# Attention of a two-layer decoder as eight pipelined jobs, with the maxima taken off the queries in PSUM

## The chip, the cores and the metric

One core of one Trainium2 chip. The metric is the device time of one execution, in microseconds, the median of the runs shown.

## The reference, cut

Six sublayers with residual and layernorm after each, on 8 batches of 128 tokens of width 128, with a context of 77 tokens per batch. The change touches the first two:

```python
    def _L0_attn_ref(x, Wq, Wk, Wv):                # 16 heads of width 8
        q, k, v = (x @ W.T for each)
        energy = jnp.einsum('bqhd,bkhd->bhqk', q, k)
        attn = jax.nn.softmax(energy / jnp.sqrt(jnp.float32(D)), axis=-1)      # D = 128
        out = jnp.einsum('bhqk,bkhd->bqhd', attn, v).reshape(B, S, D)
    def _L0_xattn_ref(q, k, v, Wq, bq, Wk, bk, Wv, bv, Wo, bo):      # q from x, k and v from the context
        scores = jnp.einsum('bhqd,bhkd->bhqk', qh, kh) / np.sqrt(D_HIDDEN)     # D_HIDDEN = 8
        scores = jax.nn.softmax(scores, axis=-1)
        attn = jnp.einsum('bhqk,bhkd->bhqd', scores, vh)
        return jnp.einsum('bsd,de->bse', concat, Wo) + bo
    x = _layernorm(x + _L0_attn_ref(x, ...))
    x = _layernorm(x + _L0_xattn_ref(x, ctx, ctx, ...))
```

Behind them come a router with two of eight experts (capacity 256), a windowed attention with the best 32 of 64 keys, a plain attention on the context and a quantised feed-forward layer. They stay as they are.

## The kernel before

Every engine has its own program, and the programs meet at counting semaphores. The batches go in pairs (`u` = 0 to 3, `p` = 0, 1 within a pair), and one pair's self attention or cross attention is a `Share`. `rounds` (L382) runs five rounds: self of pair 0 alone, three rounds in a loop with self of pair t+1 beside cross of pair t, and cross of pair 3 alone. Each engine has an `attention_round` (PE L765, ACT L1149, DVE L1474, POOL L493) that writes its order within a round out by hand. The order in it is strict: an instruction that waits holds all behind it.

The steps for one pair, with a step per batch:

- PE projects keys and queries in fp32 (`project`, L680), four matmuls per batch and kind, each into one of four column groups of a PSUM bank, heads spread over rows in groups of 32. The projection is then kept as two bf16 parts. ACT copies the high part (`keep_high`, L1127 and L1130), and the low part is a subtraction by DVE (`split_self`, L1373) for self. For cross, DVE adds the bias first (`add_bias`, L1380), ACT takes the high part and POOL subtracts (L498). Values go the same way (L690 to L693, L1136, L1387).
- PE multiplies queries by keys (`max_scores`, L708), only to find each row's maximum: DVE reduces four banks, one per head row j (`row_maxes`, L1394), into column 24 of each group of 32 in `maxes`. PE turns `maxes` by a matmul with the identity (`turn_maxes`, L719) into the share's own bank, and DVE subtracts this bank from the queries (`lower_queries`, L1402), so that the next scores come out with the maximum already taken off.
- PE multiplies keys by queries (`exp_scores`, L734) into banks 0 to 3, ACT takes the exponential (L1146), POOL (j = 0, 1: L490) and DVE (j = 2, 3: L1409) subtract the high half from it for the low part, and PE weighs the values with both parts (`weigh`, L748 to L751: 64 matmuls of 9 columns per batch). The ninth column is the sum of the row.
- DVE divides (L1419, L1426). Self adds x and takes statistics, POOL raises to the power -0.5 (L482) and DVE applies the layernorm (L1365). Cross turns its result (L757), ACT copies it (L1113), PE projects it (`output_projection`, L762 and L763), then residual and layernorm. POOL copies the result to `x2_all` (L511), from which it is stored.

Of the eight PSUM banks four (0 to 3) serve both kinds of scores. Self owns 4 and 5, cross 6 and 7, and self's keys borrow 6 and 7.

SP issues all loads in order. The first part of the packed weights (641.5 KB) and the second (776 KB, with cross weights) come before the first instruction of PE's round, which waits for `wa2_loaded`; inputs of the next pair are loaded in the loop as their buffers come free.

## Time and profile before

| what | us |
|---|---|
| median of 3 runs (lowest, highest) | 456.91 (456.37, 457.36) |
| the profiled execution's own time | 457.7 |
| its span, first to last instruction | 455.9 |
| busy in the span: PE, DVE, ACT, POOL | 291.5, 320.1, 168.7, 185.9 |
| attention's part of the span | 10.5 to 176.1 |
| chain that ended last: DVE, PE, issue, POOL, ACT | 39%, 30%, 13%, 8%, 4% |

### The profile page before, as it was taken

To read this page: it belongs to the slowest core of one execution; us is meant where nothing else is said; L and a number is where in the kernel's file an instruction comes from. 1 tells how busy PE (TensorE), PEld (TensorE's weight loads), DVE (VectorE), ACT (ScalarE), POOL (GpSimd) and SP (SyncE) were. 2 spreads that over 40 slices of the span, in tenths; PEclk is the share of its full clock that TensorE was granted. 3 is DMA by queue.
4 is the path that set the end of the run, shared out by engine and by line. 5 is a ranking of instruction groups with operands and counts; after the bars stand their busy time and mean duration, and the time that the engine had idled before them with its cause. 6 is when DMAs were issued, how large, how long until landed. Compare 5 with 4: busy or idle time off the path is not lost.

```text
span 455.9 us, 10401 instructions
## 1 busy us (share of the span) xinstructions
PE 291.5 (64%) x3613; PEld 235.3 (52%) x3613; DVE 320.1 (70%) x1383; ACT 168.7 (37%) x316; POOL 185.9 (41%) x256
## 2 busy tenths in 40 slices
PE   0579599779868658269950576377866786575322
PEld 0458378559646546149850254356754575464001
DVE  0678777886886573875006546999999999636685
ACT  0334352253443331023320257356655564122341
POOL 5041372364344541077750414556655555101001
PEclk9958656755955755569995658666777665565555
DMA  7700000100010000024612000000000000000001
GB/s 282 241 14 12 20 4 13 30 12 12 0 30 0 23 1 24 1 57 143 185 61 93 0 1 3 1 2 2 1 0 0 0 0 1 0 1 0 1 0 46
DMA packets 13616, 15.01 MB, mean 33 GB/s; under 512 B 3663, under 2 KB 10425, under 8 KB 13459
## 3 DMA queue, kind: packets, MB, share of 16 engines
q1 hardware_dynamic: 12563, 12.75, 8.9%
q0 software_dynamic: 1024, 1.89, 1.4%
q8 instruction: 16, 0.26, 0.2%
q14 instruction: 13, 0.11, 0.1%
HBM read 11.18 MB, written 3.67 MB: 33 GB/s over the span
## 4 chain that ended last, share of the span: by engine, by line
DVE 39%; PE 30%; issue 13%; POOL 8%; ACT 4%; DMA 3%; SPq 1%; DVEq 1%; POOLq 0%; ACTq 0%
DVE hT L1757 11%; DVE best L1755 9%; PE bank L680 6%; POOL parts_all L490 5%; PE bank L893 4%; DVE self_max L1394 3%; PE bank L906 3%; PE bank L842 2%; PE bank L938 2%; DMA wa<-pack_a 1%; PE bank L763 1%; PE bank L762 1%; DVE h_max L1865 1%; DVE x_all L1684 1%; PE bank L748 1%
## 5 line engine op out<-in xcount | busy, mean ns | idle before, releaser
L1757 DVE MATCH_REPLACE8 hT<-best,hT 128x96 f32<-128x96 f32 x192 | 44.0, 241 | 0.0
L490 POOL TENSOR_TENSOR parts_all<-probs_odd 128x512 bf16<-128x512 f32 (+1 forms) x16 | 20.0, 1269 | 44.6 <-ACT probs_odd L1146 44.6
L1001 PE MATMUL bank<-wa,kept 128*96 128x128 f32 x64 | 13.5, 380 | 34.3 <-DVE kept L1767 34.3
L1755 DVE MAX8 best<-hT 128x8 f32<-128x96 f32 x192 | 32.9, 243 | 0.0
L680 PE MATMUL bank<-xT_in,wa 128*128 128x128 f32 x128 | 24.1, 374 | 10.5 <-DMA wa<-pack_a 10.5
L1146 ACT ACTIVATE probs_odd<-bank 128x512 f32<-128x512 f32 (+1 forms) x32 | 16.4, 596 | 34.2 <-PE bank L734 34.2
L1001 PEld LDWEIGHTS bank<-wa,kept 128*96 128x96 f32 x64 | 10.1, 173 | 36.5 <-DVE kept L1767 36.2
L538 POOL TENSOR_TENSOR rstd<-var,neg_half 128x4 f32<-128x4 f32 x8 | 8.2, 1031 | 50.5 <-DVE var L1678 50.5
L680 PEld LDWEIGHTS bank<-xT_in,wa 128*128 128x128 f32 x128 | 23.4, 287 | 10.5 <-issue 10.5
L1010 PEld LDWEIGHTS bank<-vw,hid 96*32 96x32 f32 x512 | 23.4, 155 | 8.6 <-ACT hid L1266 8.6
L1010 PE MATMUL bank<-vw,hid 96*32 96x17 f32 x512 | 24.3, 216 | 5.6 <-ACT hid L1266 5.6
L524 POOL DMA_INDIRECT uT<-xb_dram,pair x16 | 17.8, 1110 | 18.2 <-issue 17.6
L1409 DVE TENSOR_TENSOR parts_all<-probs_all 128x512 bf16<-128x512 f32 (+1 forms) x16 | 21.2, 1366 | 5.5 <-ACT probs_all L1146 5.5
L490 POOL TENSOR_TENSOR parts_all<-probs_all 128x512 bf16<-128x512 f32 (+1 forms) x16 | 22.2, 1408 | 6.2 <-ACT probs_all L1146 6.2
L1266 ACT ACTIVATE hid<-bank 96x512 f32<-96x512 f32 x16 | 9.3, 592 | 33.9 <-PE bank L1001 33.9
L587 POOL TENSOR_TENSOR parts_all<-best,probs_all 128x768 f32<-128x768 f32 x8 | 11.9, 1486 | 23.1 <-DVE best L1755 23.1
L1394 DVE TENSOR_REDUCE self_max<-bank 128x4 bf16<-128x512 f32 x32 | 19.9, 688 | 0.6 <-PE bank L708 0.6
L498 POOL TENSOR_TENSOR cross_qT<-q_full,cross_q_high 128x512 bf16<-128x512 f32 x8 | 9.1, 1157 | 25.8 <-ACT cross_q_high L1127 25.7
L1409 DVE TENSOR_TENSOR parts_all<-probs_odd 128x512 bf16<-128x512 f32 (+1 forms) x16 | 14.7, 960 | 6.6 <-ACT probs_odd L1146 6.6
L530 POOL DMA_INDIRECT y_dram<-k_all,pair x16 | 15.8, 987 | 7.2 <-issue 4.6
L893 PE MATMUL bank<-xbT,w_in 128*128 128x256 f32 x64 | 17.5, 421 | 1.9 <-ACT xbT L1198 0.9
L1666 DVE COPY k_all<-bank 128x256 f32<-128x256 f32 x8 | 3.4, 424 | 21.2 <-PE bank L906 21.2
(324 smaller groups left out, 1032.6 us busy)
## 6 DMA issues: line engine op xcount, KB each, us to landing
w_in<-w SPq DMA_DIRECT2D x16, 256.0 KB, 2.8
wb<-pack_b SPq DMA_DIRECT2D x1, 1405.5 KB, 9.2
y_dram<-x3T_all SPq DMA_DIRECT2D x2, 512.0 KB, 6.5
xb_dram<-x_all SPq DMA_DIRECT2D x16, 64.0 KB, 1.6
got_all<-y_dram SPq DMA_DIRECT2D x2, 512.0 KB, 4.3
wa<-pack_a SPq DMA_DIRECT2D x1, 776.0 KB, 6.2
wa<-pack_a SPq DMA_DIRECT2D x1, 641.5 KB, 4.5
xT_in<-x_cols SPq DMA_DIRECT2D x8, 64.0 KB, 1.9
```

What stands on the lines that cost most here:

```text
L490: g.tensor_tensor(p_low[at][j][0:K], probs[at][j][0:K], p_high[at][j][0:K], ALU.subtract).then_inc(S("probs01_ready"), 1)
L524: g.indirect_dma_start(out=xb_all[:, e, h, :], out_offset=None, in_=xb_dram, in_offset=bass.IndirectOffsetOnAxis(ap=pair[:, e, h:h + 1], a ...
L530: g.indirect_dma_start(out=y_dram, out_offset=bass.IndirectOffsetOnAxis(ap=pair[:, e, h:h + 1], axis=0), in_=yb_all[:, e, h, :], in_offset ...
L680: last = mm(bank[dst_bank][:, gi * width:(gi + 1) * width], w[:, gi * P:(gi + 1) * P], src[:], start=True, stop=True)
L893: last = mm(bank[2 + 2 * p + c // 2][:, (c % 2) * CAP:(c % 2 + 1) * CAP], w1_in[p][:, c * P:(c + 1) * P], xbT[p][:], start=True, stop=True)
L1001: last = pe.transpose(bank[3 + h][0:SEEN, i * P:(i + 1) * P], kept[p][:, 4 * h + i, :], ident)
L1010: last = mm(bank[5][32 * q:32 * q + 32, h * (HE + 1):(h + 1) * (HE + 1)], keptT[:, q // 2 * 4 + gi * 2 + q % 2, 32 * j:32 * j + 32], vw[p] ...
L1146: sc.activation((probs_all, probs_odd)[at][0:K, j * G * T:(j + 1) * G * T], bank[j][0:K, :], ACT.Exp, scale=SCALE[share.a]).then_inc(S("ex ...
L1394: v.tensor_reduce(maxes[a][p][:, :, 32 * j + MAXROW], bank[j][:, 0:G * K].rearrange("q (g k) -> q g k", g=G), AX.X, ALU.max).then_inc(S("m ...
L1409: v.tensor_tensor(p_low[at][j][0:K], probs[at][j][0:K], p_high[at][j][0:K], ALU.subtract).then_inc(S("probs23_ready"), 1)
L1755: step = v.max(best[p][:, r, i, :], src[:, i, :])
L1757: step = v.match_replace(work[p][:, i, :], best[p][:, r, i, :], src[:, i, :], TAKEN)
```

## The change

Five things go together.

1. `Share` becomes `Job`, and the rounds become ten unrolled stages. There are eight jobs in the order self 0, self 1, cross 0, self 2, cross 1, self 3, cross 2, cross 3. A stage holds three of them: `z`, of which the layernorm is applied; `x`, from the exponent scores to the statistics; `y`, from the projections to the lowered queries. Every engine has a `stage` in place of its `attention_round`, in which the steps of x and y alternate.
2. Banks: maximum scores use 0 and 1 (two head rows at a time), exponent scores 2 and 3, jobs own 4 and 5 or 6 and 7 by turns. Keys, queries and values of a job all go through its own bank.
3. `lower_queries` moves from DVE to ACT. The maxima are reduced with their sign turned (`negate=True`). PE writes the queries into the own bank by a matmul with the identity over 512 columns and adds the turned maxima to it; ACT copies the bank to `qT`.
4. All of x is loaded at the start, into `x3_all` (columns) and `x2_all` (rows), and the context columns into `cT_all`. The loads in the loop go away.
5. The cross layernorm writes straight into `x2_all`, and POOL's copy goes away.

```diff
-        OWN = {"self": (4, 5), "cross": (6, 7)}
-        SELF_KEYS = (6, 7)
+        OWN = ((4, 5), (6, 7))
...
+        ORDER = [("self", 0), ("self", 1), ("cross", 0), ("self", 2), ("cross", 1), ("self", 3), ("cross", 2), ("cross", 3)]
+        JOBS = [Job(i, a, u) for i, (a, u) in enumerate(ORDER)]
+        def stages(stage):
+            known = [None, None] + JOBS + [None, None]
+            for i in range(len(JOBS) + 2):
+                stage(known[i], known[i + 1], known[i + 2])
...
+            def max_scores(job, p, j0):
+                if j0 == 0:
+                    pe.wait_ge(S(f"{job.a}_q_ready"), job.n(p))
+                    pe.wait_ge(S(f"{job.a}_k_ready"), job.n(p))
+                if job.i + p + j0 > 0:
+                    pe.wait_ge(S("max_ready"), job.before(p) * 4 + j0)
...
+                        last = mm(bank[j % 2][:, gi * job.K:(gi + 1) * job.K], job.qT(p)[rows, gi, :],
+                                  job.kT(p)[rows, gi, :], start=True, stop=True)
...
+            def turn_maxes(job, p):
+                pe.wait_ge(S("max_ready"), job.done(p) * 4)
+                pe.wait_ge(S(f"{job.a}_v_done"), job.n(p))
+                mm(bank[job.own[p]][:], ident_bf[:], job.qT(p)[:].rearrange("q g t -> q (g t)"), start=True, stop=False)
+                for gi in range(G):
+                    last = mm(bank[job.own[p]][:, gi * T:(gi + 1) * T], maxes[p][:, gi, :], ident_bf[:],
+                              start=False, stop=(gi == G - 1))
+                last.then_inc(S("max_turned"), 1)
...
+            def lower_queries(job, p):
+                act.wait_ge(S("max_turned"), job.done(p))
+                sc.activation(job.qT(p)[:].rearrange("q g t -> q (g t)"), bank[job.own[p]][:], ACT.Copy
+                              ).then_inc(S("qm_ready"), 1)
...
-            def lower_queries(share, p):
-                dve.wait_ge(S("max_turned"), share.scored(p))
-                qf = qT[share.a][p][:].rearrange("q g t -> q (g t)")
-                v.tensor_tensor(qf, qf, bank[OWN[share.a][p]][:], ALU.subtract).then_inc(S("qm_ready"), 1)
```

PE's new stage, in full, with the job that each step serves:

```python
            def stage(z, x, y):                       # PE; "if x", "if y" left out
                exp_scores(x, 0, 0)
                pe.wait_ge(S(f"{z.a}_sum_done"), z.n(1))
                turn_x1(y, 0); turn_x1(y, 1)          # y cross
                project(y, "k" if y.a == "self" else "q", 0), and 1
                exp_scores(x, 0, 2)
                project(y, "q" if y.a == "self" else "k", 0), and 1
                weigh(x, 0, 0); exp_scores(x, 1, 0)
                project_values(y, 0), and 1; max_scores(y, 0, 0)
                weigh(x, 0, 2); exp_scores(x, 1, 2)
                max_scores(y, 0, 2)
                weigh(x, 1, 0); max_scores(y, 1, 0); weigh(x, 1, 2); max_scores(y, 1, 2)
                turn_attention(x, 0), and 1           # x cross
                turn_maxes(y, 0)
                output_projection(x, 0), and 1        # x cross
                turn_maxes(y, 1)
```

What this does to the instructions shows best at two places. PE, the end of a stage in which x is a cross job and y a self job (L730 turns attention, L688 and L690 turn the maxima, L735 and L736 are the output projection, L704 are the next stage's exponent scores):

```order
L679 MATMUL bank<-kT,qT 128x128 x7
L730 MATMUL bank<-wa,got_all 128x128 [waits attn2_ready] x2
L688 MATMUL bank<-qT,ident_bf 128x512 [waits self_v_done,max_ready]
L690 MATMUL bank<-ident_bf,max 128x128 x4
L735 MATMUL bank<-wa,a2T 128x128 [waits a2_copied]
L736 MATMUL bank<-wa,ones_row 128x128
```

Behind them come one more pair of L735 and L736, L688 and L690 for the second batch, and then the next stage. Before, in the loop, around the output projection (L762, L763; L748 to L751 weigh the self share of the same round):

```order
L751 MATMUL bank<-self_v_low,parts_all 128x9
L762 MATMUL bank<-wa,a2T 128x128 [waits turned_copied]
L763 MATMUL bank<-wa,ones_row 128x128
L743 ISA
L748 MATMUL bank<-self_v_high,probs_all 128x9 [waits probs01_ready]
L749 MATMUL bank<-self_v_low,probs_all 128x9
```

(L762 and L763 stand there twice.) The output projection stood between the weighing of the self share's two batches; now it stands at the end of the stage, between the two turnings of maxima.

DVE, from the split of the queries to the division, in the same stage (L1327 splits keys or queries, L1340 values, L1346 are maxima, L1354 splits probabilities):

```order
L1327 TENSOR_TENSOR qT<-bank,q_high 128x512 [waits self_high] x2
L1340 TENSOR_TENSOR v_low<-bank,v_high 128x16x8 [waits self_high] x2
L1346 TENSOR_REDUCE max<-bank 128x4 [waits scores] x2
L1354 TENSOR_TENSOR parts_all<-probs_odd 77x512 [waits exp_ready] x2
L1346 TENSOR_REDUCE max<-bank 128x4 [waits scores] x2
L1362 RECIPROCAL cross_rec<-bank 128x16 [waits weighed]
L1346 TENSOR_REDUCE max<-bank 128x4 [waits scores] x2
L1362 RECIPROCAL cross_rec<-bank 128x16 [waits weighed]
L1366 TENSOR_TENSOR got_all<-bank,cross_rec 128x128 [waits cross_step]
```

The same engine before, in the loop, from the last cross maximum on:

```order
L1394 TENSOR_REDUCE cross_max<-bank 128x4 [waits scores]
L1402 TENSOR_TENSOR cross_qT<-cross_qT,bank 128x512 [waits max_turned]
L1400 REGISTER_ALU
L1402 TENSOR_TENSOR cross_qT<-cross_qT,bank 128x512 [waits max_turned]
L1402 TENSOR_TENSOR self_qT<-self_qT,bank 128x512 [waits max_turned]
L1409 TENSOR_TENSOR parts_all<-probs_odd 77x512 [waits exp_ready] x2
L1409 TENSOR_TENSOR parts_all<-probs_all 77x512 [waits exp_ready] x2
L1419 RECIPROCAL cross_rec<-bank 128x16 [waits weighed] x2
```

So maxima and splits of probabilities, which were two blocks with the lowering between them, now alternate.

SP's loads ahead of the second part of the weights:

```order
L391 DMA x_all<-x_cols 128x128 x2
L392 DMA wa<-pack_a 128x1283
L393 DMA x_all<-x_cols 128x6x128
L395 DMA x_all<-x_rows 128x8x128
L396 DMA wa<-pack_a 128x1552
```

Before, two batches of x columns, the first part of the weights, and for each of two batches one of x rows and one of context columns stood ahead of it.

## Rows read from the trace of the kernel before

**Rows 1.** Windows by stage, attention's first, third and last round: us, PE, PEld, DVE, ACT, POOL, PEclk.
```profile
10.50:33.00 22.50, 14.20 (x237) 12.21 (x237) 14.34 (x21) 8.58 (x15) 5.41 (x4) 0.74 0.43 143
...
71.00:108.90 37.90, 30.75 (x489) 25.36 (x489) 29.89 (x68) 15.21 (x32) 16.85 (x18) 0.64 0.06 16
...
146.90:176.10 29.20, 18.80 (x253) 14.70 (x253) 17.46 (x46) 8.12 (x18) 11.88 (x14) 0.62 0.04 10
```

**Rows 2.** Timeline of a full round, front, PE and ACT: start, us, engine, line, what, count.
```profile
70.87 6.14 PE L680 MATMUL bank<-xT_in,wa 128*128 128x128 f32 x32
...
72.98 0.78 ACT L1130 ACTIVATE self_k_high<-bank,wa 128x512 bf16<-128x512 f32 x1 [6.03 <-PE bank L680]
...
74.69 0.78 ACT L1130 ACTIVATE self_k_high<-bank,wa 128x512 bf16<-128x512 f32 x1 [0.93 <-PE bank L680]
...
78.36 0.45 ACT L1113 ACTIVATE x1T<-bank 128x128 f32<-128x128 f32 x2 [0.61 <-PE bank L757]
...
78.69 2.05 PE L680 MATMUL bank<-x1T,wa 128*128 128x128 f32 x16 [0.26 <-ACT x1T L1113]
```

**Rows 3.** The same timeline, DVE.
```profile
75.52 1.29 DVE L1373 TENSOR_TENSOR self_kT<-bank,self_k_high 128x512 bf16<-128x512 f32 x2 [0.19 <-ACT self_k_high L1130]
...
78.38 2.48 DVE L1394 TENSOR_REDUCE self_max<-bank 128x4 bf16<-128x512 f32 x4
...
87.65 1.64 DVE L1394 TENSOR_REDUCE cross_max<-bank 128x4 bf16<-128x308 f32 x4 [0.31 <-PE bank L708]
...
89.20 0.68 DVE L1402 TENSOR_TENSOR self_qT<-self_qT,bank 128x512 bf16<-128x512 bf16 x1
...
96.58 2.97 DVE L1409 TENSOR_TENSOR parts_all<-probs_all 77x512 bf16<-77x512 f32 x2
...
101.25 1.35 DVE L1409 TENSOR_TENSOR parts_all<-probs_odd 128x512 bf16<-128x512 f32 x2
...
17.49 2.48 DVE L1394 TENSOR_REDUCE self_max<-bank 128x4 bf16<-128x512 f32 x4
```

**Rows 4.** Windows of PE alone: us, busy (x), PEclk.
```profile
74.50:76.50 2.00, 2.00 (x14) 0.69 0.00 0
...
85.00:86.00 1.00, 1.00 (x6) 0.99 0.00 0
86.00:87.00 1.00, 1.00 (x7) 0.50 0.00 0
...
97.00:98.00 1.00, 1.00 (x39) 0.50 0.00 0
```

**Rows 5.** Timeline, turning, scores and exponentials.
```profile
24.82 0.64 PE L734 MATMUL bank<-self_qT,self_kT 32*128 32x128 bf16 x16 [0.45 <-DVE self_qT L1402]
...
89.75 0.61 PE L719 MATMUL bank<-ident_bf,cross_max 128*128 128x128 bf16 x4
...
92.93 2.05 ACT L1146 ACTIVATE probs_odd<-bank 77x512 f32<-77x512 f32 x4 [5.91 <-PE bank L734]
...
95.03 0.64 PE L734 MATMUL bank<-cross_qT,cross_kT 32*77 32x128 bf16 x8 [0.32 <-ACT probs_odd L1146]
```

**Rows 6.** Chain of waits, output projection of both batches, its first and last piece.
```profile
104.32 0.63 PE bank L762 x2
...
106.40 0.72 PE bank L763 x2
```

**Rows 7.** Timeline, from the self sum to the layernorm's last application; POOL's last copy.
```profile
72.13 0.49 DVE L1445 TENSOR_TENSOR y_sum<-attn,x_in 128x128 f32<-128x128 f32 x2
...
74.98 0.35 DVE L1365 TENSOR_SCALAR x<-y_sum,self_mv,self_rstd 128x128 f32<-128x128 f32 x1 [0.16 <-POOL self_rstd L482]
...
178.99 0.34 POOL L511 COPY x_all<-x 128x128 f32<-128x128 f32 x1 [0.20 <-DVE x L1365]
```

**Rows 8.** Loads: the chain's first piece, and the first window.
```profile
4.02 6.25 DMA wa<-pack_a
...
...
0.00:10.50 10.50, 0.00 (x0) 0.02 (x1) 0.27 (x1) 0.00 (x0) 5.82 (x26) 1.00 0.79 278
```

More of the change, by code:

```diff
@@ L382, in rounds, with before, done @@
-        def rounds(engine, round_of):
-            round_of(Share("self", 0, 1, 1), None)
-            with engine.Fori(0, PAIRS - 1) as t:
-                round_of(Share("self", t + 1, t * 4 + 3, t * 4 + 5),
-                         Share("cross", t, t * 4 + 5, t * 4 + 3, beside=1))
-            round_of(None, Share("cross", PAIRS - 1, 4 * PAIRS - 1, 4 * PAIRS - 1))
+            def before(self, p):
+                return self.i * 2 + p
+            def done(self, p):
+                return self.i * 2 + (p + 1)
@@ new lines, in stage @@
+            def stage(z, x, y):
+                if z:
+                    power(z, 0)
+                    power(z, 1)
+                if x:
+                    low_probs(x, 0)
+                if y and y.a == "cross":
+                    low_queries(y, 0)
+                    low_queries(y, 1)
+                    low_keys(y, 0)
+                    low_keys(y, 1)
+                if x:
+                    low_probs(x, 1)
+            stages(stage)
+            pool.wait_ge(S("pool_consts"), 20)
@@ new lines, in exp_scores @@
+            def exp_scores(job, p, j0):
+                if job.i + p + j0 > 0:
+                    pe.wait_ge(S("exp_ready"), job.before(p) * 4 + j0)
+                if j0 == 0:
+                    pe.wait_ge(S("qm_ready"), job.done(p))
+                for gi in range(G):
+                    for j in (j0, j0 + 1):
+                        rows = slice(32 * j, 32 * j + 32)
+                        last = mm(bank[2 + j % 2][0:job.K, gi * T:(gi + 1) * T], job.kT(p)[rows, gi, :],
+                                  job.qT(p)[rows, gi, :], start=True, stop=True)
@@ L752, in weigh @@
[L752 to L757 removed]
+                        out_h = bank[job.own[p]][:, h * (HD + 1):(h + 1) * (HD + 1)]
+                        mm(out_h, p_high[p][j][0:K, gi, :], job.v_high(p)[0:K, h, :], start=True, stop=False)
+                        mm(out_h, p_high[p][j][0:K, gi, :], job.v_low(p)[0:K, h, :], start=False, stop=False)
@@ L821, in attention_round @@
-                if both:
-                    pe.wait_ge(S("cross_sum_done"), c.n(1))
-                if c and not s:
-                    for p in (0, 1):
-                        turn("attn2", c.n(p), attn["cross"][p], OWN["cross"][p])
-                    for p in (0, 1):
-                        output_projection(c, p)
+                        project(y, "k" if y.a == "self" else "q", p)
+                if x:
+                    exp_scores(x, 0, 2)
+                if y:
+                    project(y, "q" if y.a == "self" else "k", 0)
+                    project(y, "q" if y.a == "self" else "k", 1)
@@ L1179, in _ @@
             act.wait_ge(S("wa_loaded"), 16)
-            rounds(act, attention_round)
+            stages(stage)
             def copy4(name, dst, banks, rows=P, halves=(0, 1)):
@@ L1404, in split_probs, with low_values, row_maxes @@
-            def split_probs(share, p):
-                K, at = KEYS[share.a], share.slot(p)
+            def low_values(job, p):
+                a, K = job.a, job.K
+                dve.wait_ge(S(f"{a}_high"), high(a, "v", job.u, p))
+                v.tensor_tensor(job.v_low(p)[0:K, :, 0:HD], bank[job.own[p]][0:K, 0:D].rearrange("q (h d) -> q h d", h=HEADS),
+                                job.v_high(p)[0:K, :, 0:HD], ALU.subtract).then_inc(S(f"{a}_v_done"), 1)
+            def row_maxes(job, p, j0):
+                for j in (j0, j0 + 1):
+                    dve.wait_ge(S("scores"), job.before(p) * 4 + (j + 1))
+                    v.tensor_reduce(maxes[p][:, :, 32 * j + MAXROW],
+                                    bank[j % 2][:, 0:G * job.K].rearrange("q (g k) -> q g k", g=G), AX.X, ALU.max,
+                                    negate=True).then_inc(S("max_ready"), 1)
@@ L1549, in _ @@
             dve.wait_ge(S("wa2_loaded"), 16)
-            dve.wait_ge(S("pool_consts"), 20)
-            chain = {"self": Steps("self_step", 8), "cross": Steps("cross_step", 6)}
-            rounds(dve, attention_round)
+            dve.wait_ge(S("pool_consts"), 18)
+            chain = {"self": Steps("self_step"), "cross": Steps("cross_step")}
+            stages(stage)
             dve.wait_ge(S("wb_loaded"), 16)
```

642 lines of the change are left out of this document (252 added, 390 removed).

## The prediction

> **What bounds the kernel now.** I read the stage windows first. Attention takes 10.5 to 176.1 us of the 455.9 us span: one opening round of 22.5 us, three alike of 38.0 us, a closing round of 29.2 us [rows 1]. Only this part changes, apart from loads and stores around it. In a full round PE is busy 30.8 of 37.9 us and DVE 29.9 us, so neither is the bound by itself; each is close. The timeline shows them taking turns: PE projects while DVE waits, DVE takes maxima while PE waits [rows 2, 3]. So the length of a round is set by which wait lies on the path, and by the granted clock, which is 0.64 on average and changes twice in a round [rows 1, 4].
>
> PE prices. Four projection matmuls at the low clock (1.2 GHz) take 1.71 us (the distance between the two key copies of ACT, which follow PE: 72.98, 74.69), eight at 2.4 GHz 2.05 us [rows 2]. Of the weighing matmuls 39 pass in a microsecond, so 32 take about 0.85 us [rows 4]. Turning one pair's maxima is 0.61 us, eight score matmuls 0.64 us with their drain (0.45 in a stream) [rows 5], the output projection of both batches 104.32 to 107.12 = 2.8 us, at the low clock [rows 6]. DVE prices: a split 0.65, four maxima 2.48 (self) or 1.64 (cross), two splits of probabilities 1.35 us with POOL apart and 2.97 beside it [rows 3]. ACT: a high copy 0.7 to 0.8, four exponentials 2.05 us [rows 2, 5].
>
> **The change, step by step.** Ten stages replace five rounds. A stage interleaves the back half of job x with the front half of job y; only z's layernorm application is left from the job before. Eight jobs: s0 s1 c0 s2 c1 s3 c2 c3. I lay one stage of each kind out, from the moment PE starts x's first exponent scores.
>
> *Stage X (x cross, y self).* Front: scores 0.45, keys 3.4, scores 0.45, queries 1.65 + 1.0 (the clock rises about 4.8 us after the projections begin, as in the round shown: they begin at 70.87, and a mean of 0.69 from 74.5 to 76.5 puts the rise at 75.7 [rows 2, 4]), PE done at 7.0. The last query then needs ACT 0.8 and DVE 0.75: 8.6. Keys and queries share a bank now, so queries also wait for the key split, but with two batches that costs nothing. Middle: values and low parts till 10.1, then DVE without a real pause: eight maxima 5.0, second split of probabilities 1.4, reciprocals and division 1.0, and 0.4 of handoffs, because only two banks hold max scores and PE refills them only after DVE has read them: 17.9. PE waits up to 1.6 us here. The first split of probabilities (1.4) lies in the front and is covered by PE's query projections. Tail: PE can start the two attention transposes at 16.5, behind the division; 0.9 for them, 1.0 for the first turn of maxima (0.61, plus 0.4 for the new matmul, which has as many columns as the four together, less their drain), 2.9 output projection, 1.0 second turn: 22.3. DVE's cross sums and statistics lie beside. In the old round the output projection lay beside DVE's and ACT's work on the self share; now no DVE work is left to put beside it, and the next stage's exponent scores and projections are queued behind it.
>
> *Stage S (x self, y cross).* Front: scores 0.45, two transposes 0.85, then the copies of x1T wait on ACT behind the lowered queries (0.7) and two exponentials (1.0): projections start at 1.95; queries 3.4, scores 0.45, keys 1.4 at the low and 1.0 at the full clock: PE is done at 8.2. The key bias stands behind two probability splits on DVE, the first of which needs an exponential that ACT starts at 6.8: splits 7.35 to 8.75, biases to 9.6. Middle: values, ACT's key copy and POOL's low keys (10.7), scores, low values: 12.3; eight maxima 3.4 (0.43 each in a stream), splits 1.45, reciprocals and division 1.0, handoffs: 18.4. Tail: one turn 1.0 and a handoff: 19.5.
>
> A pair is 41.8 us against 38.0 today. **Lowered queries** as such: four subtractions of 0.68 us leave DVE per round [rows 3], four copies of about 0.7 us go to ACT (busy 15.2 of 37.9), and PE gains 0.4 each. A copy of 512 columns is not in the trace; the bounds are 0.22 (half of the two x1T copies of 128 columns) and 0.78 (a key copy of 512 columns with bias and scale) [rows 2]; I take 0.7, near the second, which has the same size. It lies on no path in X, on the S path with one.
>
> *All stages.* Opening: today the first exponent scores start at 24.8 [rows 5]. Queries now wait for the key split and the key bank (+1.8), maxima of one batch no longer run as four (three gaps of 0.35), the turn is 0.4 longer: 28.0. Then 19.0 (x and y self: X without output projection), 20.4 (S, but x1 of s0 comes only through statistics, power and application, 3.2 us [rows 7]: +0.9), 22.3, 19.5, 22.3, 19.5, 24.0 (both cross: S, +0.9 for x1 of s3, tail of X), 13.3 (c3 alone: four exponentials and POOL's four splits in line 6.6, weighing 1.8, division, transposes, copy 2.0, projection 2.9). Sum: 28.0 + 160.3 = 188.3, where the last output projection ends at 176.1 today.
>
> **Loads.** PE and DVE begin only when the second part of the weights has landed (4.02 + 6.25 = 10.27) [rows 8]. Ahead of it now stand six more batches of x columns and all eight of x rows, 14 x 64 KB (128 x 128 fp32) = 896 KB, instead of two of x rows and two of context columns, 205 KB. 690 KB at the 278 GB/s of the first 10.5 us is +2.5 us [rows 8]; taken 2.4. The bounds are 0 (queues served side by side) and 3.4 us (205 GB/s, if small packets go slower). Eight later pairs of small loads vanish; they were hidden. At the end POOL's copy of x2 goes away (0.34 us [rows 7]), worth 0.4 with its handoff.
>
> Sum: 188.3 + 2.4 - 0.4 - 176.1 = +14.2. Since an S front follows straight on the fp32 matmuls of an X tail, the clock may rise sooner there; I take 0.5 us each off for three: -1.5. 455.9 + 12.7 = 468.6 span; the profiled execution's own time is 457.7 for 455.9, 0.8 above the median of 456.91, so 457.7 + 12.7 - 0.8 = **469.6 us**. The registers and branches of the loop go too; in the opening round, which stands outside the loop, four maxima take the same 2.48 us [rows 3], so nothing is counted for them.
>
> **Rivals.**
> *Full clock, faster.* Work in a stage is more even: no pause of PE in my layout is over 1.6 us. If the clock then stays at 2.4 GHz, X loses 2.5 (projections), 1.3 (output projection), 1.2 (turns, transposes) = 5.0, S 3.2; over the stages 3.3 + 3.2 + 5.0 + 3.2 + 5.0 + 3.2 + 5.0 + 1.6 = 29.5: 469.6 + 1.5 - 29.5 = 441.6. The point from which it wins is a mean granted clock in attention of about 0.8. Against it: PE fell to 1.2 GHz at 86.0 us although it was busy through the whole microsecond before and after, and it stayed there through 2.8 us of output projections and dense weighing [rows 4, 6]. The Trainium skill (TensorE: Matmul & The Clock Gate, HAM oscillation — how this bites in real kernels) ties the fall back to half rate to stretches in which PE stands idle; by that rule alone the clock would stay up here and the result would be this rival's. The fall at 86.0 speaks against it. Chance 0.12.
> *Better overlap.* My handoffs are too wide, or the rise comes early in every front: X 19.9, S 18.1, a pair of 38.0 as today. 3.5 pairs x 3.8 = 13.3 less: 456.3, with a spread of 450 to 461. DVE's own work falls by 2.7 us a pair for the lowered queries and up to 2 for less contention, which speaks for it. Chance 0.17, of which 0.09 faster, 0.04 within 0.2%, 0.04 slower.
> *More waits.* ACT holds four kinds of work in a fixed order; if each stage loses another 1.2 us at a handoff behind exponentials, 8 x 1.2 = 9.6: 479. Chance 0.11.
> *The forecast* itself: 0.60, from 462 to 475.
>
> A measurement of this kernel can tell about 0.2% (0.9 us) from no change. Faster: 0.12 + 0.09 = 0.21; same 0.04; slower 0.04 + 0.11 + 0.60 = 0.75. The range must leave out no more than 0.2: from 451, which drops the full clock and the bottom of the second rival, to 479. The forecast's own range is 462 to 475.
>
> **What would show it.** Right: PE starts projections near 12.9; self-after-cross stages (first x scores to next) of 22 us, the others of 19 to 20; PE alone busy with the output projection at the end of a cross stage while DVE waits 3 to 4 us for `wo_done`; clock back to low in the middle of each stage, mean near 0.62; attention ends near 189. Wrong: a mean clock over 0.8 in attention, stages under 19 us, or a start still at 10.5. The parts from routing to the end should keep their length, 280 us.

## The result and the profile after

| | before | after |
|---|---|---|
| median, us | 457.13 | 480.9 (477.68 to 483.76, 4 runs) |
| ratio to before, 95% interval | | 1.0508 [1.0417, 1.06] |
| the profiled execution's own time, its span | 457.7, 455.9 | 478.65, 476.4 |
| attention, first projection to the first turning for the router | 10.5 to 176.1 = 165.6 | 11.7 to 194.2 = 182.5 |
| the rest | 279.8 | 282.2 |
| PE busy in attention, mean granted clock | 125.35, 0.65 | 150.93, 0.62 |

The change costs 5%, and 16.9 of the 20.5 us by which the span grew lie in attention. The windows of the kernel after, from the opening on, cut where PE starts x's first exponent scores (columns as in [rows 1]); the fourth stage really starts at 92.29, so the cut at 91.80 gives it 0.5 us of the stage ahead of it:

```profile
11.70:29.76 18.06, 10.86 (x78) 8.20 (x79) 8.34 (x14) 5.26 (x8) 0.00 (x0) 0.80 0.55 206
29.76:48.13 18.37, 15.63 (x239) 12.44 (x238) 12.45 (x28) 8.53 (x16) 4.09 (x4) 0.69 0.01 2
48.13:71.30 23.17, 19.73 (x245) 15.98 (x244) 12.68 (x33) 9.09 (x18) 8.90 (x10) 0.50 0.01 2
71.30:91.80 20.50, 17.99 (x246) 14.55 (x246) 13.82 (x31) 9.12 (x18) 5.10 (x6) 0.67 0.01 2
91.80:112.40 20.60, 17.14 (x249) 13.45 (x247) 13.05 (x36) 8.53 (x18) 8.86 (x10) 0.67 0.05 15
112.40:134.20 21.80, 19.39 (x250) 15.78 (x248) 14.39 (x34) 9.12 (x18) 5.11 (x6) 0.66 0.01 2
134.20:156.60 22.40, 19.74 (x245) 15.99 (x244) 12.69 (x34) 8.87 (x18) 8.86 (x10) 0.50 0.05 14
156.60:180.60 24.00, 19.92 (x256) 15.72 (x254) 12.78 (x34) 9.25 (x20) 8.88 (x10) 0.64 0.00 1
180.60:194.20 13.60, 10.54 (x171) 7.99 (x170) 5.82 (x15) 5.37 (x11) 5.08 (x6) 0.50 0.08 21
```

The reader is to see three things. PE, the first number behind the length, is busy in 15.6 to 19.9 us of each full stage of 18 to 24 us, while DVE (the third) has 12.4 to 14.4: PE is now the fuller of the two, where before both had some 30 of 37.9 us. The granted clock, third from the end, is 0.50 in two stages of one kind (x self, y cross: 48.13 and 134.20) and 0.67 in the third (91.80), and the two without a rise are the long ones. And the two stages with x cross and y self, with the cut at 92.29, take 21.0 and 21.8 us, less than the 22.3 that I had laid out.

What the clock does shows in two stages that issue the same instructions. PE in the front of the stages at 92.29 and 134.21 (timeline, columns as in [rows 2]; one matmul in fp32 leaves two records):

```profile
94.23 3.62 PE L653 MATMUL bank<-x1T,wa 128*128 128x128 f32 x16 [0.72 <-ACT x1T L1111]
97.79 0.40 PE L704 MATMUL bank<-qT,kT 32*128 32x128 bf16 x8
98.11 2.01 PE L653 MATMUL bank<-cT_all,wa 128*128 128x77 f32 x16
...
136.16 3.78 PE L653 MATMUL bank<-x1T,wa 128*128 128x128 f32 x16 [0.72 <-ACT x1T L1111]
139.87 0.61 PE L704 MATMUL bank<-qT,kT 32*128 32x128 bf16 x8
140.41 3.70 PE L653 MATMUL bank<-cT_all,wa 128*128 128x77 f32 x16
```

Windows of PE alone in the same two fronts (us, busy, PEclk):

```profile
92.30:97.50 5.20, 4.48 (x26) 0.50 0.18 52
97.50:104.40 6.90, 5.95 (x99) 0.99 0.01 2
104.40:112.40 8.00, 6.20 (x128) 0.50 0.01 2
134.20:139.40 5.20, 4.48 (x26) 0.50 0.19 52
139.40:146.40 7.00, 7.00 (x71) 0.50 0.01 2
```

Until 5.2 us into the stage the two are alike: projections 1.94 and 1.95 us behind the stage's start, PE busy for 4.48 us. Then the first gets 6.9 us at 2.4 GHz, in which the 16 records of the keys take 2.01 us; the second, with PE busy in all of the next 7.0 us, gets none, and there they take 3.70 us.

The end of a stage with x cross (y self), timeline of PE, DVE and ACT:

```profile
87.15 0.69 PE L730 MATMUL bank<-wa,got_all 128*128 128x128 f32 x2
...
87.63 0.63 PE L688 MATMUL bank<-qT,ident_bf 128*128 128x512 bf16 x1
...
88.48 0.74 PE L735 MATMUL bank<-wa,a2T 128*128 128x128 f32 x2
...
89.15 0.79 PE L736 MATMUL bank<-wa,ones_row 1*128 1x128 f32 x2
...
89.98 0.29 DVE L1384 TENSOR_TENSOR got_all<-bank,x 128x128 f32<-128x128 f32 x1 [1.44 <-PE bank L736]
...
91.32 0.61 PE L688 MATMUL bank<-qT,ident_bf 128*128 128x512 bf16 x1
...
91.72 0.63 PE L690 MATMUL bank<-ident_bf,max 128*128 128x128 bf16 x4
...
92.29 0.61 PE L704 MATMUL bank<-qT,kT 32*128 32x128 bf16 x8
...
92.39 0.60 ACT L1091 ACTIVATE qT<-bank 128x512 bf16<-128x512 f32 x1 [3.07 <-PE bank L690]
```

This is the tail as forecast: transposes, a turn, an output projection of 88.48 to 91.32 = 2.8 us at the low clock (2.8 in [rows 6]), a turn, all in line on PE with no idle time. It takes 92.29 - 87.15 = 5.1 us, where I had 5.8. DVE waits 1.44 us for the first output projection, and 1.16 us for the second; I had said 3 to 4. The bias row (L736) takes as long as the projection itself. A copy of the lowered queries takes 0.60 us; I had taken 0.7.

The maxima of DVE and their scores on PE, in the page's groups (busy, mean ns, idle before and what ended it):

```profile
L1346 DVE TENSOR_REDUCE max<-bank 128x4 bf16<-128x512 f32 (+1 forms) x64 | 34.5, 583 | 5.8 <-PE bank L679 5.7
L679 PE MATMUL bank<-kT,qT 32*128 32x128 bf16 (+1 forms) x256 | 16.5, 261 | 17.5 <-DVE max L1346 17.5
```

PE idles 17.5 us of the span ahead of maximum scores for DVE to have read the bank, and DVE 5.8 us for the scores. The exchange over two banks, of which this is the sign, I had priced at 0.4 us in a stage X. How much of the idle time costs anything is read from four_banks below.

### The profile page after: what moved, and what is told of

It reads as the page before. It is cut to its first block, busy times and chain, and to the rows that moved or that the text cites. A ratio compares the mean times of both kernels' runs of the same rounds, so it can differ in the third digit from the quotient of the medians.

```text
span 476.4 us, 10004 instructions
## 1 busy us (share of the span) xinstructions
PE 323.1 (68%) x3629; PEld 257.3 (54%) x3629; DVE 305.8 (64%) x1367; ACT 179.9 (38%) x332; POOL 173.8 (36%) x246
## 4 chain that ended last, share of the span: by engine, by line
DVE 41%; PE 39%; issue 7%; ACT 5%; DMA 3%; POOL 3%; SPq 0%; DVEq 0%; POOLq 0%; ACTq 0%
DVE hT L1662 11%; PE bank L653 8%; DVE best L1660 8%; DVE max L1346 4%; PE bank L848 4%; PE bank L861 3%; DVE parts_all L1354 3%; PE bank L704 2%; PE bank L679 2%; PE bank L797 2%; DMA wa<-pack_a 2%; PE bank L893 2%; PE bank L736 1%; DVE h_max L1770 1%; DVE x_all L1589 1%
## 5 line engine op out<-in xcount | busy, mean ns | idle before, releaser
L1346 DVE TENSOR_REDUCE max<-bank 128x4 bf16<-128x512 f32 (+1 forms) x64 | 34.5, 583 | 5.8 <-PE bank L679 5.7
L653 PE MATMUL bank<-x_all,wa 128*128 128x128 f32 x128 | 22.4, 344 | 13.6 <-DMA wa<-pack_a 11.7
L719 PE MATMUL bank<-v_high,parts_all 128*128 128x9 bf16 (+1 forms) x256 | 29.1, 168 | 0.0
L720 PE MATMUL bank<-v_low,parts_all 128*128 128x9 bf16 (+1 forms) x256 | 29.1, 168 | 0.0
L653 PEld LDWEIGHTS bank<-x_all,wa 128*128 128x128 f32 x128 | 20.5, 251 | 15.0 <-issue 12.4
L679 PE MATMUL bank<-kT,qT 32*128 32x128 bf16 (+1 forms) x256 | 16.5, 261 | 17.5 <-DVE max L1346 17.5
L720 PEld LDWEIGHTS bank<-v_low,parts_all 128*128 128x128 bf16 (+1 forms) x256 | 26.0, 102 | 0.0
L719 PEld LDWEIGHTS bank<-v_high,parts_all 128*128 128x128 bf16 (+1 forms) x256 | 26.0, 102 | 0.0
L1091 ACT ACTIVATE qT<-bank 128x512 bf16<-128x512 f32 x16 | 9.6, 597 | 41.6 <-PE bank L690 41.6
L1101 ACT ACTIVATE probs_odd<-bank 128x512 f32<-128x512 f32 (+1 forms) x32 | 17.3, 590 | 11.6 <-PE bank L704 11.4
L679 PEld LDWEIGHTS bank<-kT,qT 32*128 32x128 bf16 x256 | 10.0, 117 | 21.3 <-issue 12.4
```

The lines of the kernel that those rows point to most:

```text
L653: last = mm(bank[job.own[p]][:, gi * width:(gi + 1) * width], w[:, gi * P:(gi + 1) * P], src, start=True, stop=True)
L679: last = mm(bank[j % 2][:, gi * job.K:(gi + 1) * job.K], job.qT(p)[rows, gi, :], job.kT(p)[rows, gi, :], start=True, stop=True)
L719: mm(out_h, p_low[p][j][0:K, gi, :], job.v_high(p)[0:K, h, :], start=False, stop=False)
L720: last = mm(out_h, p_low[p][j][0:K, gi, :], job.v_low(p)[0:K, h, :], start=False, stop=True)
L1346: v.tensor_reduce(maxes[p][:, :, 32 * j + MAXROW], bank[j % 2][:, 0:G * job.K].rearrange("q (g k) -> q g k", g=G), AX.X, ALU.max, negate=T ...
```

## The experiments

All ratios are to the kernel before on the same chip, from the medians of several executions. Attention, its clock and the rest are from one profiled execution of each, and move with the clock of that execution: attention in after and again, the same kernel, differs by 4.1 us. A stage "with x self" below is one with y cross.

| kernel | median | ratio [95%] | attention | clock | PE busy there | rest |
|---|---|---|---|---|---|---|
| before | 457 to 459 | 1 | 165.6 | 0.65 | 125.4 | 279.8 |
| after | 480.90 | 1.0508 [1.0417, 1.06] | 182.5 | 0.62 | 150.9 | 282.2 |
| again | 481.25 | 1.0466 [1.0422, 1.0511] | 186.6 | 0.61 | 152.9 | 283.0 |
| dve_lower | 484.30 | 1.0563 [1.0528, 1.0597] | 181.9 | 0.62 | 145.8 | 289.0 |
| weights_first | 478.61 | 1.0421 [1.0383, 1.046] | 187.3 | 0.61 | 154.0 | 281.3 |
| four_banks | 471.43 | 1.0258 [1.0205, 1.0311] | 174.8 | 0.65 | 144.9 | 281.6 |
| act_only | 463.19 | 1.0092 [1.0048, 1.0136] | 170.2 | 0.63 | 132.0 | 280.8 |
| fill | 485.81 | 1.0583 [1.0549, 1.0617] | 192.6 | 0.60 | 171.6 | 280.3 |
| no_bias | 468.16 | 1.0224 [1.0178, 1.027] | 170.7 | 0.70 | 134.8 | 282.6 |
| four_first | 466.41 | 1.0165 [1.0122, 1.0207] | 176.5 | 0.65 | 146.4 | 283.2 |
| bias_after | 465.28 | 1.0148 [1.0103, 1.0193] | 165.2 | 0.68 | 135.8 | 286.9 |
| bias_pad | 459.28 | 1.0001 [0.9969, 1.0033] | 169.9 | 0.66 | 139.7 | 280.7 |
| whole_best | 463.51 | 1.0109 [1.0063, 1.0154] | 174.1 | 0.65 | 127.7 | 279.6 |
| bias_before | 452.86 | 0.9886 [0.9846, 0.9926] | 158.9 | 0.66 | 116.4 | 280.2 |

**dve_lower**: the lowering goes back to DVE in the changed kernel; no identity matmul, no copy of ACT.

```diff
-                mm(bank[job.own[p]][:], ident_bf[:], job.qT(p)[:].rearrange("q g t -> q (g t)"), start=True, stop=False)
...
-                sc.activation(job.qT(p)[:].rearrange("q g t -> q (g t)"), bank[job.own[p]][:], ACT.Copy
-                              ).then_inc(S("qm_ready"), 1)
...
+                v.tensor_tensor(qf, qf, bank[job.own[p]][:], ALU.subtract).then_inc(S("qm_ready"), 1)
```

> The changed kernel with one part undone: the maxima are subtracted by DVE as before, the matmul of 512 columns and ACT's copy are gone, banks and stages stay. Theory A (the changed stages are bound by PE: its busy time in attention grew by 25.6 us, of which the identity matmuls are 16 x 0.4 us = 6.4): DVE's 16 x 0.68 us lie where DVE waits, and the time falls by 4 to 7 us against the changed kernel, to some 474 to 477. Theory B (the interleaving with its handoffs is all of the loss, PE's added work lies in waits): within 2 us of the changed kernel's 480.9. Theory C (DVE bounds the stages): slower than the changed kernel by up to 11 us.

The whole, 484.30, came out slower than again (481.25), but 7.1 us of it are gaps in an untouched loop behind attention, of which more under bias_pad. Without them it would be some 477 us, about 4 us under again, which is where theory A ends: an estimate, not a measurement. Attention alone does not settle it. It takes 181.9 us against 182.5 in after and 186.6 in again, with 5 us less of PE's busy time; the clock rises in other stages in each of the three, and the opening and the six stages that have the same mean clock as in after differ from it by -0.8 to +0.5 us, -0.6 us in sum. So the lowering is not the bulk of the 20 us, and its share lies between nothing and some 4 us.

**act_only**: the kernel before with the lowering alone moved to PE and ACT.

```diff
+                mm(bank[OWN[a][p]][:], ident_bf[:], qT[a][p][:].rearrange("q g t -> q (g t)"), start=True, stop=False)
...
+                sc.activation(qT[share.a][p][:].rearrange("q g t -> q (g t)"), bank[OWN[share.a][p]][:], ACT.Copy
+                              ).then_inc(S("qm_ready"), 1)
...
-                v.tensor_tensor(qf, qf, bank[OWN[share.a][p]][:], ALU.subtract).then_inc(S("qm_ready"), 1)
```

> The kernel before with only the lowered queries changed: PE adds the maxima to the queries in PSUM, ACT copies; rounds, banks and loads as before. Theory A: 16 matmuls of 0.4 us more on PE, in a part of the round where PE waits for DVE's maxima, and DVE's lowering was on the path for one query: between 1 us less and 4 us more than before, 457 to 461. If the lowered queries were the cause of most of the loss, some 470 to 480.

It costs 0.92%, 4.2 us, with PE 6.6 us busier at a clock of 0.63 against 0.65. In the old order relieving DVE at PE's expense is a loss, above the range of theory A (461) and far from the 470 of its rival; whether by the matmuls or by the clock was not told apart.

**four_banks**: two head rows of maximum scores go to banks 0 and 1, the next two to 2 and 3, which the exponent scores leave free in turn.

```diff
-                    pe.wait_ge(S("max_ready"), job.before(p) * 4 + j0)
+                    pe.wait_ge(S("max_ready"), job.before(p) * 4 + j0 - 2)
+                if j0 == 2 and p == 0 and x:
+                    pe.wait_ge(S("exp_ready"), x.done(1) * 4)
...
-                        last = mm(bank[j % 2][:, gi * job.K:(gi + 1) * job.K], job.qT(p)[rows, gi, :],
+                        last = mm(bank[j][:, gi * job.K:(gi + 1) * job.K], job.qT(p)[rows, gi, :],
```

> The changed kernel, with the maximum scores of head rows 2 and 3 in banks 2 and 3 instead of 0 and 1, so that PE may run one group ahead of DVE's maxima; all else stays. PE waited 17.5 us for maxima in the changed kernel and DVE 5.7 us for scores. Theory A (PE's work bounds, its waits in the middle of a stage lie on the path too): 4 to 8 us less, 473 to 477, with DVE's waits for scores near 1 us. Theory B (the middle is DVE's work and nothing else): 0 to 3 us less.

A large piece: 1.0258 against 1.0508 and 1.0466, 9.5 to 11.4 us, more than even theory A had (4 to 8). The same two groups of lines as above, in this kernel:

```profile
L1348 DVE TENSOR_REDUCE max<-bank 128x4 bf16<-128x512 f32 (+1 forms) x64 | 34.1, 581 | 0.7 <-PE bank L681 0.5
L681 PE MATMUL bank<-kT,qT 32*128 32x128 bf16 (+1 forms) x256 | 16.1, 260 | 11.0 <-ACT probs_odd L1103 8.8 <-DVE max L1348 2.1
```

DVE's idle time for scores fell from 5.8 to 0.7 us and PE's for DVE from 17.5 to 2.1, while 8.8 us of a new wait came up, for the exponentials that hold banks 2 and 3. Attention is 7.7 us shorter than in after. Stage by stage, with the mean clock of the stage behind it: the opening takes 15.5 us against 18.1 (PE's clock 0.83 against 0.80), the two stages X 20.6 and 20.5 against 21.0 and 21.8 (0.67 against 0.66), the second stage S 19.9 against 20.1 (both 0.67). These and the other stages at like clocks make 4.9 us. The other 2.8 us lie in the two stages S that had no rise in after: 21.7 and 21.1 against 23.2 and 22.4 us, at 0.58 against 0.50. Whether the banks brought these rises or chance did is not shown; four_first, with the same banks, has them in the same two stages.

**weights_first**: one line of SP's moved, the second weights ahead of the remaining x.

```diff
             sp.dma_start(wa[:, 0:COLS_A["wq2"][0]], pack_a[:, 0:COLS_A["wq2"][0]]).then_inc(S("wa_loaded"), 16)
+            sp.dma_start(wa[:, COLS_A["wq2"][0]:WIDTH_A], pack_a[:, COLS_A["wq2"][0]:WIDTH_A]).then_inc(S("wa2_loaded"), 16)
...
-            sp.dma_start(wa[:, COLS_A["wq2"][0]:WIDTH_A], pack_a[:, COLS_A["wq2"][0]:WIDTH_A]).then_inc(S("wa2_loaded"), 16)
```

> The changed kernel with one part undone: the second part of the weights is loaded ahead of the large loads of x. The first projection began 1.2 us later in the changed kernel (11.71 for 10.51). Theory A: 1.2 to 1.5 us less, 479.5, which may hide in the spread of runs; the start in the profile is at 10.5 or before. If x's later landing is waited for, PE waits for it at the second job's keys.

PE starts at 8.4 instead of 11.7, more than theory A had. By the ratios the whole gains between 0.45% (against again) and 0.9% (against after), 2 to 4 us; the intervals overlap, so by these runs a gain is likely and not sure. **four_first** has both edits.

> The changed kernel with four banks for the maximum scores and the second part of the weights loaded ahead of x. The single edits took 10.8 and 3.6 us off (471.4 and 478.6 beside 458.9 for the kernel before, 482.2 for the changed kernel by its ratio of 1.0508). Theory A: both add up, 467 to 470, still slower than before.

It gives 1.0165, 0.9% under four_banks: the two pieces add.

**again** is the changed kernel unaltered, **fill** has five fp32 matmuls of 128 columns more in each stage, where PE waits for maxima.

```diff
+            def fill(x, n):
+                if x:
+                    for _ in range(n):
+                        mm(bank[x.own[1]][:, 256:384], ident, ident, start=True, stop=True)
```

> The changed kernel unchanged, beside the kernel before on this chip: a second profile and six more times. All theories: 480 to 483, ratio about 1.05. It tells how far a stage's length moves from one execution to the next: if the granted clock rises at other places, stages of the same kind will differ by 2 to 3 us, and attention as a whole by a few us around 182.5.

> The changed kernel with five idle-time matmuls of 128 columns in fp32 in each stage that has a back half, where PE waits for DVE's maxima (two ahead of the second group of maximum scores, three ahead of the third); they write columns 256 to 383 of x's bank, which nobody reads. If the granted clock is held down by PE's waits (theory D), its mean in attention goes from 0.62 towards 0.8 and the time falls by 5 to 20 us. If not (theory A), the clock stays near 0.62 and what does not fit into the waits comes on top: 0 to 6 us more.

In the profile of again the second stage S, which begins there at 94.06, took 22.4 us at 0.50, where the profile of after has 20.1 at 0.67. The first 5.2 us of it and the next 7.0, windows of PE in again:

```profile
94.10:99.30 5.20, 4.48 (x26) 0.50 0.19 52
99.30:106.30 7.00, 7.00 (x71) 0.50 0.01 2
```

The first window is that of after, 92.30 to 97.50, to the last digit of busy time; the second is at the other clock. So which fronts get the rise differs between executions of one kernel. Fill made PE busier by 18.7 us and the mean clock no higher (0.60 against 0.61), with a whole 4.6 us longer: filling PE's waits does not hold the clock up.

**no_bias**: the output projection without its bias row.

```diff
-                mm(own, a2T[p][:], A("wo"), start=True, stop=False)
-                mm(own, ones_row[:], A("bo", 1), start=False, stop=True).then_inc(S("wo_done"), 1)
+                mm(own, a2T[p][:], A("wo"), start=True, stop=True).then_inc(S("wo_done"), 1)
```

> The changed kernel without the matmul that adds bo in the output projection (bo is zero in the inputs, so only the work is left out): 1.4 us less of PE per cross job, in the tail of four stages. Theory A (the tail is PE alone and on the path): 4 x 1.4 = 5.6 us less, 475. Theory B (PE's tail lies beside other work): less than 2 us.

What the expectation says of the bias is mistaken: it is not zero (the inputs draw it with a spread of 0.1), so this kernel leaves out the addition of bo, for which L736 was busy 6.3 us in all. The whole fell by 13.1 us against again, more than twice the 5.6 that lie in line, and the clock in attention was 0.70: the three stages S ran at 0.67, 0.67 and 0.77. The direct part and that of the clock are taken up in the next two kernels, which keep the bias. The projection itself, in the groups of lines of no_bias and then of after:

```profile
L735 PE MATMUL bank<-wa,a2T 128*128 128x128 f32 x16 | 4.7, 451 | 0.2 <-ACT a2T L1128 0.2
```

```profile
L736 PE MATMUL bank<-wa,ones_row 1*128 1x128 f32 x16 | 6.3, 497 | 0.0
L735 PE MATMUL bank<-wa,a2T 128*128 128x128 f32 x16 | 6.2, 491 | 0.2 <-ACT a2T L1129 0.2
```

**bias_after** and **bias_before** keep the bias and give it to POOL, which adds it once to x1; the cross sum then reads x1 + bo. One matmul at the start spreads bo over the rows. (For want of semaphores the zeroing and the storing count on one that POOL waits for anyway.)

```diff
+                        g.tensor_tensor(x1b[p][:], x1[p][:], bo_all[:], ALU.add).then_inc(S("x1b_ready"), 1)
...
-                    v.tensor_tensor(y_sum["cross"][p][:], bank[OWN["cross"][p]][:, 0:D], x1[p][:], ALU.add
+                    dve.wait_ge(S("x1b_ready"), c.n(p))
+                    v.tensor_tensor(y_sum["cross"][p][:], bank[OWN["cross"][p]][:, 0:D], x1b[p][:], ALU.add
```

> The changed kernel with four banks for the maximum scores and the second weights loaded first (as four_first, 466.4 us), and with the output bias added by POOL to x1 instead of by a one-row matmul of PE: the same output. It separates what the bias matmul costs directly from what it did to the clock. Theory A (the bias matmul lay on the path at the low clock, 1.4 us for each of four output projections, and without it the clock rises in more of the stages): 5.6 us directly and a mean granted clock of 0.69 or more in attention, as without the bias (0.70), so 455 to 459 us. Theory B (only the direct part, the clock rises by chance): clock 0.65 again, 460 to 462 us. Theory C (POOL's adds stand behind its low copies and the cross sum waits for them): 464 us or more.

> The kernel before with the output bias added by POOL to x1 instead of by a one-row matmul of PE: the same output. In the kernel before the output projection has work of DVE and ACT beside it, but PE's queue stands behind it: the one-row matmuls cost 1.4 us of 2.8 in each of four rounds. Theory A: most of it lies on PE's path, 3 to 6 us less, 451 to 454 us against 457. Theory B: it was covered by the self share's work beside it, within 1 us of the kernel before. Theory C: the clock too rises earlier or stays longer: under 450 us, with a mean granted clock over 0.70 in attention (0.65 before).

bias_before meets theory A and is faster than both kernels of this case: 452.86 us, 1.1% under the kernel before, attention 158.9 against 165.6. Its clock is 0.66 against 0.65, and eight bias rows of 0.72 us [rows 6] are 5.8 us, so the direct cost is most of what was saved. bias_after has attention of 165.2 at 0.68, near theory A, but a rest of 286.9; its total, 465.28, lies in the range of theory C. Theory C's reason does not hold: DVE idles 4.8 us ahead of the cross sums, 4.3 of them for PE. **bias_pad** is bias_after with 24 memsets of one column ahead of DVE's program.

```diff
+            for i in range(24):
+                v.memset(pad[:, i:i + 1], 0.0)
```

> bias_after with 24 one-column memsets ahead of VectorE's program, which do nothing for the output and run before the first loads land: they only shift every later instruction of VectorE in its program. bias_after and dve_lower both had a rest after attention of 286.9 and 289.0 us where all others have 280 to 283, both with 24 packets of queue q14 instead of 13, and VectorE idle with issue ahead of a MAX8 (4.5 and 7.1 us) in the untouched window loop. Theory A (where the loop lies in VectorE's program decides, not what the kernel computes): the rest changes, to 280 to 283 us, q14 back to 13 packets, no issue ahead of MAX8, 458 to 461 us in all. Theory B (the loss comes with the change itself): rest 286 to 289, 465 us, q14 at 24.

The instruction queue q14 on the page of bias_after (packets, MB, share):

```profile
q14 instruction: 24, 0.20, 0.1%
```

The first maximum of the window loop in its groups of lines:

```profile
L1675 DVE MAX8 best<-probs_all 128x8 f32<-128x96 f32 x64 | 11.1, 244 | 9.2 <-ACT probs_all L1211 4.8 <-issue 4.5
```

The same queue on the page of bias_pad:

```profile
q14 instruction: 14, 0.11, 0.1%
```

And the same maximum in its groups of lines:

```profile
L1678 DVE MAX8 best<-probs_all 128x8 f32<-128x96 f32 x64 | 11.1, 244 | 4.7 <-ACT probs_all L1212 4.7
```

Theory A holds: 24 instructions that do nothing make the kernel 6 us faster by medians (1.0001 against 1.0148). The packets of the queue fall from 24 to 14, "issue" ahead of MAX8 is gone, and the rest is 280.7, 6.2 less than in bias_after. That DVE's instructions are fetched again in passes of the loop when the loop lies badly is a reading, not shown; what is shown is that the place in the program decides. The Trainium skill (Runtime: NRT & Kernel Launch, Instruction fetch mechanics) says that a taken branch whose target is outside the instructions held must wait for a fetch; the packets and the gaps agree with it.

**whole_best** adds to these the lowering on DVE and one group of 16 score matmuls per batch, in place of two groups of 8 with weighing between. The second batch's last exponent scores move ahead of the weighing, and DVE's first maxima behind the split of probabilities.

```diff
-                    max_scores(y, 0, 0)
+                    pass
                 if x:
+                    exp_scores(x, 1, 2)
                     weigh(x, 0, 2)
-                    exp_scores(x, 1, 2)
                 if y:
-                    max_scores(y, 0, 2)
+                    max_scores_all(y, 0, x)
                 if x:
                     weigh(x, 1, 0)
-                if y:
-                    max_scores(y, 1, 0)
-                if x:
                     weigh(x, 1, 2)
                 if y:
-                    max_scores(y, 1, 2)
+                    max_scores_all(y, 1)
```

> The changed kernel with all that helped and two parts more: four banks for the maximum scores, second weights first, bias added by POOL, the lowering back on VectorE (no identity matmul, no ACT copy), and all four head rows of one batch scored at once (16 matmuls, two groups of scores a stage instead of four), with exponent scores ahead of the weighing. Theory A (handoffs between PE and VectorE were the rest of the loss): attention 155 to 160 us against 165.2 in bias_after, 450 to 455 us if the rest is 281. Theory B (VectorE's maxima and PE's weighing now stand in line instead of beside each other): attention 165 us or more, 458 us or more. The rest may be 281 or 287 us, by where the window loop comes to lie.

The time is in theory B's range: attention 174.1 against 169.9 in bias_pad, although PE is busy 12 us less. Windows of its attention:

```profile
8.90:183.00 174.10, 127.65 (x1938) 107.23 (x1938) 119.20 (x264) 63.42 (x129) 60.87 (x70) 0.65 0.10 32
```

Neither PE (127.65) nor DVE (119.20) is near the 174 us, so they wait for each other more than before. The likely cause is that the small alternating groups had laid the two beside each other; as the lowering and two orders changed with them, that is argued and not shown.

## Why the prediction was wrong in size

The direction of the forecast held, and so did its picture of the tail: the output projection and the turns stand in line on PE at the end of a stage. The number, 469.6 us with 451 to 479, was 11.3 us too low, and the time lies 1.9 above the range. The step that failed is the clock in the fronts of the stages S; the opening and the exchange over two banks were mis-sized beside it, and hidden by other errors. By its own steps:

- **The opening and the loads**: PE began at 11.7, not 12.9. The 690 KB more ahead of the weights cost 1.2 us, half of the 2.4 taken. The second weights take 8.3 us from issue to landing instead of 6.2, so the bytes cost 2.1, near the sum; but SP issues them at 3.18 instead of 4.02, with two loads ahead of them in place of four, and that I had left out. The opening itself took 18.1 us against 17.5 (19.5 in again). First exponent scores at 29.8 against 30.4.
- **Stage X** (x cross, y self): 22.3 forecast, 21.0 and 21.8 measured. The layout was too wide by 1.3 and 0.5 us, 0.7 of the first in the tail.
- **Stage S** (x self, y cross): here the step failed. I had written that the clock rises about 4.8 us after the projections begin, in every front, and even earlier in three of them (-1.5). In the kernel before that was so in all three full rounds: projections begin at 32.89, 70.87 and 108.79, and the windows below put the rises at 38.2, 75.7 and 113.3, 4.5 to 5.3 us later. In the kernel after two of the three stages of this kind had no rise at all: 23.2 and 22.4 us against 20.4 and 19.5 forecast. The one with a rise took 20.1; there it came at 97.5, 3.3 us after the projections began. In again, two of three lacked it too. A front without the rise costs 22.4 - 20.1 = 2.3 us. What decides between the two stays open: the rows of the two fronts are alike until the rise. Windows of PE in the kernel before:

```profile
38.00:39.00 1.00, 1.00 (x10) 0.90 0.00 0
75.00:76.00 1.00, 1.00 (x8) 0.63 0.00 0
113.00:114.00 1.00, 1.00 (x9) 0.86 0.00 0
```

- **The other stages**: 18.4 (19.0), 24.0 (24.0), 13.6 (13.3). Summed over all stages the excess is 164.45 - (160.3 - 1.5) = 5.6 us, and attention ends at 194.2 against 189.2.
- **The rest**: taken unchanged less 0.4 for POOL's copy, measured +2.4, so 2.8 off. PE's busy time there rose from 166.20 to 172.22 with the clock from 0.65 to 0.62. The rests of the new order run from 279.6 to 283.2 in the variants without the instruction gap, those of the old order from 279.8 to 280.8, so a share of the change in it is possible and not shown.
- **From the profile to the median**: I took the median 0.8 below the profiled execution's own time, as before. Now it is 2.25 above. With 5.0 for attention, 2.8 for the rest, 0.45 for what lies around the span (2.25 us against 1.8) and 3.05 here, the miss of 11.3 is whole. The last is chance: in again the profiled execution was 2.4 above its median.
- **Lowered queries, on no path in X and with one copy in S**: the size given to PE, 0.4 each or 6.4 for 16, was met (6.6 in act_only, 5.2 in dve_lower). In the old order it costs 4.2 us of time; here the estimate from dve_lower is about 4, and attention shows between nothing and that.
- **Handoffs over two banks**: 0.4 us in a stage X and 0.25 in S by the sum, and 1.05 in the opening (three gaps of 0.35). four_banks gives back 9.5 to 11.4 us in all. At like clocks it is 2.6 us in the opening, 0.4 and 1.3 in the stages X and 0 to 0.3 in the others, so the opening's term was less than half of what it should be; another 2.8 us came with the clock in two stages S, and what is left of the difference lies outside attention or between executions. The stages' length was nearly right all the same, because other pieces of the layout were too long: errors that cancel, which is luck. My rival of more waits (1.2 us a stage, 479) came near the total, but placed the loss at ACT.
- **The bias row**: I had it inside the 2.8 us of the output projection and did not ask whether the half of it was needed on PE.

The rival of the full clock is refuted: 0.62, with PE busy 83% of attention against 76% before, and 7.0 of 7.0 us busy from 139.40 on at 0.50. The rule of the Trainium skill that I had weighed (TensorE: Matmul & The Clock Gate, HAM oscillation — how this bites in real kernels), which ties the fall to idle stretches, does not by itself foretell a clock that stays low while PE is busy throughout. The Trainium skill (TensorE: Matmul & The Clock Gate, What's actually happening) says that the number of matmuls before the rise differs from run to run of one kernel; after and again agree, 20.1 and 22.4 us for the same stage.

Where the 5% went, by ratios: two banks 2.1 to 2.5%; the place of the second weights 0.9% (four_banks to four_first, with intervals that just overlap); the bias row 1.6% (four_first to bias_pad). Each of these holds what the clock did with it. With these three mended the pipelined kernel stands at 1.0001, and it is still 1.15% behind the old order with the bias mended. In those two profiles PE is busy 139.7 and 116.4 us in attention at the same clock, 0.66. Some 5 to 7 us of the 23 are the identity matmuls (5.2 less in dve_lower, 6.6 more in act_only); the remainder was not told apart.

## What to carry to other kernels

When two engines hand banks to each other, count the banks per operation before you regroup the work: halving them cost 2.1 to 2.5% here, and PE's idle time ahead of one line pointed to it, though not to its size. Before you carry a clock rise over into a layout, ask what it costs if it stays away: the rise came in every full round of the kernel before, and in one of three stages S after. Before an engine is relieved, look at which engine gets the work and whether it already stands in line: PE was given 25 us more and had no room, while the piece worth moving off PE was a bias row of one partition, as dear as the projection it was added to. Compare, too, the parts that a change does not touch: in bias_after 24 idle instructions, which only shifted a loop that nobody edited, were worth 6 us.

## What the runs showed of the hardware

- The same front of the same kernel rises to 2.4 GHz in one execution (after, 92.29: 20.1 us) and not in another (again, 94.06: 22.4 us), with PE busy for 4.48 us of its first 5.2 in both; the six runs of again spread over 476.59 to 483.62 us. More work in PE's pauses did not raise the mean clock (0.60).
- A matmul over one row took as long here as one over 128 rows, both with 128 columns in fp32: L736 497 ns, L735 491 ns.
- The untouched window loop of DVE ran 4.5 and 7.1 us of "issue" longer in two of twelve variants, with 24 instead of 13 or 14 packets in the instruction queue q14, and in bias_pad 24 instructions ahead of it took that away.
